# Four attention layers on one core: layer 1's transposed scores from split operands, maximum rows applied by two half-height products, and a new order of steps

**Profiler page.** One profiled execution on the slowest core, in us unless ns is written; L12 is line 12 of the kernel. 1 busy time (PEld: TensorE's weight loads), 2 busy tenths in 40 slices (PEclk: granted clock), 3 DMA queues, 4 the chain that ended last, 5 costly groups with the idle time before them and its releaser, 6 DMA issues.

```text
span 373.8 us, 4592 instructions
## 1 busy us (share of the span) xinstructions
PE 344.5 (92%) x1766; PEld 153.3 (41%) x1766; DVE 244.8 (65%) x323; ACT 191.3 (51%) x235; POOL 52.4 (14%) x36
## 2 busy tenths in 40 slices
PE   8968998999889997889999999997999999999995
PEld 5443232344334342443343444543443344645442
DVE  1799788777876758598866336984993053691063
ACT  3634677878664267845566536145236814514220
POOL 5000000000007500000000435022200002204800
PEclk9875899999999999999999999998999999999998
DMA  8000000000000000000000000000000000000002
GB/s 303 17 0 2 0 1 3 0 2 0 2 0 2 0 0 2 2 2 2 0 4 0 2 0 0 2 0 1 2 3 2 2 0 0 2 0 2 0 10 103
DMA packets 1460, 4.43 MB, mean 12 GB/s; under 512 B 192, under 2 KB 544, under 8 KB 1312
## 3 DMA queue, kind: packets, MB, share of 16 engines
q1 hardware_dynamic: 1440, 4.15, 3.0%
HBM read 2.99 MB, written 1.05 MB: 11 GB/s over the span
## 4 chain that ended last, share of the span: by engine, by line
PE 75%; DVE 14%; ACT 6%; issue 4%; ACTq 0%; DVEq 0%
PE attn_acc L961 13%; PE attn_acc L955 11%; PE products L926 7%; PE products L930 7%; PE products L915 5%; PE products L876 5%; PE products L842 4%; PE products L846 4%; PE products L920 4%; DVE neg_max L660 3%; DVE neg_max L663 3%; DVE neg_max L666 3%; ACT probs L538 3%; PE products L854 2%; PE products L1010 2%
## 5 line engine op out<-in xcount | busy, mean ns | idle before, releaser
L538 ACT ACTIVATE probs<-products 128x1024 f32<-128x1024 f32 x128 | 126.7, 1024 | 79.4 <-PE products L936 32.2
L663 DVE TENSOR_REDUCE neg_max<-products 128x2 f32<-128x1024 f32 x64 | 75.9, 1220 | 19.7 <-PE products L876 19.6
L961 PE MATMUL attn_acc<-probs,v 128*128 128x512 f32 x128 | 62.3, 607 | 0.0
L955 PE MATMUL attn_acc<-probs,v 128*32 128x512 f32 x384 | 51.1, 612 | 0.5 <-ACT probs L538 0.5
L392 POOL TENSOR_TENSOR prob_sum<-prob_sum,probs 128x1024 f32<-128x1024 f32 x16 | 37.6, 2351 | 69.7 <-ACT probs L538 68.6
L666 DVE TENSOR_REDUCE neg_max<-products 128x1 f32<-128x1024 f32 x32 | 37.6, 1219 | 7.4 <-PE products L881 5.3
L392 POOL TENSOR_TENSOR prob_sum<-probs 128x1024 f32<-128x1024 f32 x4 | 9.4, 2354 | 231.4 <-ACT probs L538 231.4
L660 DVE TENSOR_REDUCE neg_max<-products 128x4 f32<-128x1024 f32 x32 | 37.4, 1219 | 3.7 <-PE products L889 3.6
L961 PEld LDWEIGHTS attn_acc<-probs,v 128*128 128x128 f32 x128 | 22.6, 189 | 22.7 <-issue 19.8
L930 PE MATMUL products<-rows_a,rows_b 128*128 128x512 f32 x64 | 30.6, 600 | 0.5 <-DVE neg_max L666 0.4
L392 DVE TENSOR_TENSOR prob_sum<-prob_sum,probs 128x1024 f32<-128x1024 f32 x8 | 9.8, 1222 | 19.9 <-ACT probs L538 19.7
(11 more groups left out here) (138 smaller groups left out, 387.2 us busy)
## 6 DMA issues: line engine op xcount, KB each, us to landing
w<-w_rest SPq DMA_DIRECT2D x1, 1235.5 KB, 7.4
x<-x SPq DMA_DIRECT2D x2, 512.0 KB, 4.3
tmp<-row_selector SPq DMA_DIRECT2D x1, 512.0 KB, 8.2
y<-x SPq DMA_DIRECT2D x1, 512.0 KB, 2.6
y<-x SPq DMA_DIRECT2D x2, 256.0 KB, 2.0
w<-w_first SPq DMA_DIRECT2D x1, 147.0 KB, 2.3
rounded_a<-max_rows SPq DMA_DIRECT2D x8, 4.0 KB
rows_a<-max_rows SPq DMA_DIRECT2D x4, 2.0 KB
```

Source lines behind the costliest of these rows:

```text
L538: nc.scalar.activation(P[:, n % NP, :], slot(s), ACT.Exp, scale=SCALE[L]).then_inc(read_act, 1)
L663: nc.vector.tensor_reduce(out=m[:, 2 * t:2 * t + 2], in_=slot(s).rearrange("p (a n) -> p a n", a=2), op=ALU.max, axis=AX.X, negate=True).t ...
L955: mm = nc.tensor.matmul(acc[32 * j:32 * j + 32, h], lhs, P[:, b_no[q] % NP, halves[a]], start=t0 == 0 if L == 0 else t0 % 2 == 0, stop=t0 ...
L961: mm = nc.tensor.matmul(acc[:, h], V13[b][:, t0, :], P[:, b_no[q] % NP, h], start=t0 == first, stop=t0 == last)
```

**Timings so far.**

- time, median of 3 runs (range): 372.79 us (372.54 to 373.32)
- the profiled execution: its time; its span: 375.87 us; 373.8 us
- mean granted TensorE clock: 0.965
- PE busy: 344.5 us (92%), 1766 products
- DVE busy: 244.8 us (65%)
- ACT busy: 191.3 us (51%)
- POOL busy: 52.4 us (14%)

**Reference program.**

```python
# layer 0: 4 heads of depth 4, softmax over the queries
S = einsum('bhdn,bhdm->bhnm', Wq x + bq, Wk x + bk);  A = softmax(S, axis=-2)
x = gamma * (Wo (v A) + bo) + x
# layer 1: one head of depth 16, no scale
attn = softmax((Wq x + bq)^T (Wk x + bk), axis=2);  x = x + gamma * v attn^T
# layer 2: 8 heads of depth 16, keys and values from a 2x2 mean pool (256 points), group norms, softmax * v, projection
# layer 3: one head of depth 128, group norm, softmax(q k^T / sqrt(128)) v, output projection
```

**Modification.** Layer 1's q and k products now repeat the 16 rows of their weights eight times over the 128 rows. As in layer 0, ACT writes a signed rounded part to `HT` and DVE the sum of product, bias and `HT` to `RA` or `RB`, so that rows hold rounded parts and remainders in all four combinations. A and B of layer 1 both read `RA` and `RB`; `FA` and `FB` are no longer written in that layer. The B tile is a pair of 64-row float32r products and, since the maxima have no row in the operands any more, a second pair that adds them. `M3` (128 by 1024) is replaced by `MR` (128 by 512): the maxima of the first half of the queries in row 0, those of the second half in row 64; `max_picker` has ones in rows 0 and 64. In layers 1 and 3 the maxima are then added by a pair of 64-row products, `pick[rows, :]` by `MR[rows, :]`. One DMA in place of two lays down the maxima of layer 1, and PE waits for it behind the first pair of the first B tile and no longer ahead of it. `fold` gets two DVE operations of one column each (the signed biases). `ORDER` is new.

```diff
-        M3 = [sb(f"max3_rows{b}", [128, N], F32R) for b in range(B)]
+        MR = [sb(f"max_half_rows{b}", [128, HALF], F32R) for b in range(B)]
...
-                    elif L == 1:
-                        for h in range(2):
-                            row = WIDE * h + ONE
-                            sp.dma_start(FA[b][row:row + 1, halves[h]], ZR[4 * h:4 * h + 4, i, :]).then_inc(maxrows_in[b], 16)
...
-                        sp.dma_start(M3[b][0:1, :].bitcast(F32), ZR[0:8, i, :]).then_inc(maxrows_in[b], 16)
+                        sp.wait_ge(cleared, 13)
+                        sp.dma_start(MR[b][0:WIDE + 1:WIDE, :].bitcast(F32), ZR[0:8, i, :]).then_inc(maxrows_in[b], 16)
...
-                        if L == 0:
+                        if L in SPLIT:
                             lo = nc.vector.scalar_tensor_tensor(
-                                out=(RA if kind == "k" else RB)[b][:, h], in0=slot(s)[:, h], scalar=w("b0" + kind),
-                                in1=HT[:, split0.index(s) % 2, h].bitcast(F32), op0=ALU.add, op1=ALU.add)
+                                out=(RA if (kind, L) in (("k", 0), ("q", 1)) else RB)[b][:, h], in0=slot(s)[:, h],
+                                scalar=w(f"b{L}{kind}"), in1=HT[:, split.index(s) % 2, h].bitcast(F32), op0=ALU.add, op1=ALU.add)
...
-                    if t == 0 and L != 3:
+                    if t == 0 and L in (0, 2):
                         pe.wait_ge(maxrows_in[b], max_count(L, b, g))
...
-                            mm = nc.tensor.matmul(slot(s)[:, h], FB[b][rows, 128 * t:128 * (t + 1)], FA[b][rows, h],
-                                                  start=True, stop=True)
+                            nc.tensor.matmul(slot(s)[:, h], RB[b][rows, 128 * t:128 * (t + 1)], RA[b][rows, h],
+                                             start=True, stop=False)
...
+                    if L in (1, 3):
                         if t == 0:
-                            pe.wait_ge(cleared, 12)
+                            pe.wait_ge(cleared, 13)
                             pe.wait_ge(maxrows_in[b], max_count(L, b, g))
-                        for h in halves:
-                            mm = nc.tensor.matmul(slot(s)[:, h], pick[:, :], M3[b][:, h], start=False, stop=True)
+                        for i, h in enumerate(halves):
+                            rows = slice(WIDE * i, WIDE * i + WIDE)
+                            mm = nc.tensor.matmul(slot(s)[:, h], pick[rows, :], MR[b][rows, :], start=False, stop=True)
...
-    "NNVAANANAVAAAAATAAABAABABABAABPTBAABAPBABABAPBABBA"
+    "NNVAAAAANANAAVATAAAABABABABAABPTBABPABABAPBABPAPAB"
```

More of the change, by code:

```diff
@@ L39 @@
 RING = 3
-MAX_DMAS = {0: 1, 1: 2, 2: 1, 3: 1}
+MAX_DMAS = {0: 1, 1: 1, 2: 1, 3: 1}
+SPLIT = (0, 1)
 NP = 13
@@ L92 @@
 ORDER = (
-    "NNVAANANAVAAAAATAAABAABABABAABPTBAABAPBABABAPBABBA"
[L94 to L102, removed]
+    "NNVAAAAANANAAVATAAAABABABABAABPTBABPABABAPBAPABPAB"
+    "APBABTABAPBAPBABABPBATPPBABPABBPBAAPBABABPAPBABTBA"
+    "BPAVPABPPABEAEBBPBEBPBAAPNNTVABABAPBAABPAPBABABPTA"
+    "BAPBABAPAPBAPPAABPPABAPBAPAAPTPBABPABAPPPBBBPTPPBE"
+    "BPPBBEPBNPBBBNPPBPNNBPBABAPBAPAVAPAPAEAETNEBBABBAB"
+    "ANANBAPABAPABPTAAVAPAPBBBBAPABBABABETPPPEPBEBPBEYB"
+    "EPPPPNNPBPPNNBBPAAPAPAPPAABPPAPEAPVETNBNPBPNNNBAAA"
+    "APPVAPAABAAPTAPAPAABBABAPBABPTBBBPPPPBBBBBBBBEPPPP"
+    "PEEBEYEPNPNBBNNVAAPAAPAAPABAPPTPEPBBPBBBEPPBBBPPPP"
+    "PEPPPPPPEPPPP"
 )
@@ L185, in attention_layers @@
     full_no = {s: n for n, s in enumerate([s for s in half_no if s[:2] != ("k", 2)])}
-    split0 = [s for s in half_no if s[1] == 0]
+    split = [s for s in half_no if s[1] in SPLIT]
     top_no = number(("top",))
@@ L268, in attention_layers @@
         RT = sb("recip_rows", [128, 128], F32R)
-        lob = {k: sb(f"lo_bias_{k}", [128, 1]) for k in "kq"}
+        lob = {(L, k): sb(f"lo_bias{L}_{k}", [128, 1]) for L in SPLIT for k in "kq"}
         pick = sb("max_picker", [128, 128], F32R)
@@ L371, in x_upd_before @@
             return len([p for p in plan[:plan.index(s)] if p[0] == "bcast" and p[1] != 2])
-        q0_no = {s: n for n, s in enumerate([s for s in split0 if s[0] == "q"])}
+        q0_no = {s: n for n, s in enumerate([s for s in split if s[:2] == ("q", 0)])}
         def q0_parity(b, p):
@@ L448, in _ @@
                 nc.gpsimd.memset(V2[b][:, :, :, :, D2:D2 + 1], 1.0).then_inc(cleared, 1)
-            nc.gpsimd.memset(pick[0:1, :].bitcast(F32), 1.0).then_inc(cleared, 1)
+            for a in range(2):
+                pool.wait_ge(cleared, 11 + a)
+                nc.gpsimd.memset(pick[WIDE * a:WIDE * a + 1, :].bitcast(F32), 1.0).then_inc(cleared, 1)
             for s in plan:
@@ L526, in _ @@
                     zr = ZR[0:rows, i, :]
-                    nc.scalar.activation(zr.bitcast(F32R) if L in (0, 3) else zr, slot(s)[0:rows, 0:128],
+                    nc.scalar.activation(zr if L == 2 else zr.bitcast(F32R), slot(s)[0:rows, 0:128],
                                          ACT.Identity).then_inc(read_act, 1)
@@ L625, in _ @@
                             dve.wait_ge(act_copy, half_no[s] + 1)
-                        if L == 0:
+                        if L in SPLIT:
                             lo = nc.vector.scalar_tensor_tensor(
-                                out=(RA if kind == "k" else RB)[b][:, h], in0=slot(s)[:, h], scalar=w("b0" + kind),
-                                in1=HT[:, split0.index(s) % 2, h].bitcast(F32), op0=ALU.add, op1=ALU.add)
-                            if kind == "q" and h.start == 0:
+                                out=(RA if (kind, L) in (("k", 0), ("q", 1)) else RB)[b][:, h], in0=slot(s)[:, h],
+                                scalar=w(f"b{L}{kind}"), in1=HT[:, split.index(s) % 2, h].bitcast(F32), op0=ALU.add, op1=ALU.add)
+                            if (kind, L) == ("q", 0) and h.start == 0:
                                 lo.then_inc(q0_lo_half, 1)
@@ L1051, in rows0, with rows1 @@
         return z.reshape(128, -1)
-    def rows1(m, ones):
-        z = np.zeros((2, WIDE, m.shape[-1]), np.float32)
-        z[:, 0:D1] = m
-        if ones:
-            z[:, ONE] = 1
-        return z.reshape(128, -1)
+    def rows1(m):
+        return np.tile(m, (2 * WIDE // D1, 1))
     def rows2(m):
@@ L1067 @@
     s0q[:, D0:2 * D0] = s0q[:, 3 * D0:4 * D0] = -1
+    s1q, s1k = np.zeros((2, 2, 2, D1, 1), np.float32), np.zeros((2, 2, 2, D1, 1), np.float32)
+    s1q[:, 1] = -1
+    s1k[:, :, 1] = -1
     group_mask = np.zeros((2, 2, GROUP, 2), np.float32)
```

28 lines of the change are left out of this document (16 added, 12 removed), and 2 rows, old and new, of the table REST.

**Effect.** New time over old: 0.992, so faster.

| | before | changed |
|---|---|---|
| time, median (range) | 372.91 us (372.54 to 373.32) | 369.78 us (369.27 to 370.87) |
| ratio (95% interval) | | 0.992 (0.9895 to 0.9944) |
| the profiled execution: time; span | 375.87; 373.8 us | 369.77; 367.6 us |
| mean granted clock | 0.965 | 0.970 |
| PE; DVE; ACT; POOL busy | 344.5; 244.8; 191.3; 52.4 us | 339.6; 246.5; 192.3; 52.0 us |

The forecast was 3.6. The profiled execution of before lay 3.1 us over its median: in it the clock falls in layer 2's norm of batch b. Of the 84 executions of that kernel timed with the experiments, the 25 with the same mean clock of 0.965 take 375.6 to 376.2 us, the others 372.3 to 374.3. So the stages are compared here with a second profile of before (`before_again`, span 372.1).

A forecast was written before the change was run, and what follows sets the result against it. PE, with 75% of the chain, bounds the kernel where dense. Terms 0, -3.0, -1.1, -4.0, +2.7, +0.6, +1.2 sum to -3.6: profiled 375.87 to 372.3 us; less 3.1 over the median, 369.2; range 364.5 to 373.3.

The forecast's parts named there:

- the change of shape: PE going from 128-row to 64-row products and back, claimed to cost 0.43 us besides the pairs.
- stage 2: Layer 1, batch a: eight cheaper B tiles, less about 0.4 for the new order, -3.0 us on PE's path.
- The view that the prediction named: Sign: layer 1 of batch a, from its first B tile to its bcast, shorter by 3 us.
- Stage 3: Layer 1, batch b: only PE savings ahead of DVE's gapless work count, five B tiles, 2.1 us; middle taken, -1.1.
- the prediction's sign: Sign: `x` of batch b updated only about 1 us earlier, counted relative to layer 1's stage.
- Stage 4: Layer 2's norm, batch b: POOL's hold gone -2.1, B3a.1 no longer awaited -0.4, q at full clock -1.5; -4.0 us.
- the half clock: Layer 2's q product, batch b, slow after PE idles, partly at 1.2 GHz; full clock was to save 1.5 us.
- Stage 5: B3a.2 and B3a.3 move behind layer 2's q and first maxima of batch b, making PE the pace: +2.7 us.
- stage 6: Layer 2, batch b, tail: eight B tiles paced by ACT cost 1.3, less 0.7 for saved changes of shape; +0.6 us.
- stage 7: From B3a.4 to the end, layer 3's maxima: ten tiles at +0.17 and two at -0.26; +1.2 us.
- The first rival: The change of shape is hidden, layer 3 saving 4.1 us in place of +1.0: 364.1 us; chance 0.17.
- third rival: Slower: PE idles some 2 us before layer 2's norm product, batch b, and its clock falls: 375.7 us; chance 0.10.

The follow-up runs named there:

- the order alone: The kernel before with only the new `ORDER`, none of the code changes: 373.91 us, ratio 0.9982.
- the code alone: The changed kernel with the `ORDER` of before: 373.47 us, ratio 1.0004.
- 128-row maxima: The changed kernel, new order kept, with layer 3's maxima added by two 128-row products as before: 369.57 us, ratio 0.9882.
- the five tiles with the maxima first: The changed kernel, but five of layer 3's B tiles take their pair of maxima before the 128-row products: 369.51 us, ratio 0.9883.
- the zeros: Fifteen idle-time products of zeros on PE, added to the changed kernel, 370.97 us; to it with five tiles' maxima first, 370.00; with 128-row maxima, 371.31.

**Why the prediction was right.**

The mechanisms were right: the price of a pair, the change of shape that is not hidden, and the hold by POOL that the new order removes. Two stages were mis-sized and one loss was counted twice, and these errors cancel by luck.

*Layer 1's price and stage 2.* A pair behind a pair costs 0.23 us, where 0.21 to 0.22 was forecast. From layer 1's top of batch a to layer 2's norm product the changed kernel takes 37.43 us for 40.38, 2.9 less where 3.0 was forecast; but the order puts 0.6 more ahead of the top, so the stage as a whole gives 2.3. In the 37.43 are 0.64 us in which PE waits behind a DVE operation that POOL holds up (last section); the forecast had no such hold. The view that the prediction named, first B tile to bcast, shows 1.8 (28.75 for 30.54) and not 3, since the first B tile itself comes earlier and one more tile of layer 0 stands in that stretch.

*Stage 3, mis-sized.* "Five B tiles, 2.1", halved for waits, was -1.1; it measured -2.9. Between layer 1's top and layer 3's first A tile the trace of before has 32 records of L920, four a tile, so all eight tiles; the changed kernel has 14 of L923, two a tile, so seven. Five was a miscount: at the forecast price the eight tiles are worth 3.4. 2.7 came through (27.58 to 24.86), of which the order alone gives 0.7, as it moves work in and out of this stretch, and the code on top of it 2.0. That waits take most of it holds only with the old order, as the code alone shows. The part that DVE paces behind them did not get shorter, as forecast (14.26 us for the maxima before, 14.41 now). Counted from layer 1's top, the update of `x` of batch b begins 2.4 us earlier (40.64 for 43.01), where the prediction's sign was about 1.

*Stage 4, right in the hold, but with the half clock counted twice.* The hold (2.0 us) went, as worked out, and B3a.1's place gave another 0.3 ahead of the norm. The 1.5 for q at half clock is real against the first profile alone (8.21 to 6.52), since most executions of before don't have it. It was part of the 3.1 us by which that profile lay over the median, and the prediction took those 3.1 off as well. The Trainium skill, SBUF — State Buffer, section Who interferes with whom, has DVE and GpSimd take turns at a shared pair of ports; the 2.42 us beside POOL's 2.34, and 0.35 without it, agree.

*Stage 5, mis-sized.* +2.7 forecast, +0.8 measured, -0.1 ahead of the first maximum. The sum counted the tile that comes in and not the PV that leaves (0.86). It also priced B3a.2 and B3a.3 at 2.3 to 2.35 here, though by the prediction's own section on layer 3's maxima a 64-row step follows them and they save 0.26 each; against 128-row maxima in the same order they save 0.12 and 0.24.

*Stages 6 and 7.* +0.1 for +0.6, and +1.4 for +1.2. In stage 6 the order alone gives +0.4, and the pair of B3a.4 takes 0.2 off. The change of shape was priced at 0.43 from layers 0 and 1; the five tiles with the maxima first put it at 0.39 in layer 3, and the 128-row maxima at 1.2 us from layer 3's norm to the end. The first rival, hidden, is out. The Trainium skill, TensorEngine Tiling (Array Packing), section Tiling Modes, that a change of mode drains the engine, agrees with the 0.39.

*The clock.* The third rival's mechanism is there: in both profiles of the changed kernel one stretch at 1.2 GHz, behind the idle time at one norm of layer 2 or the other, at 1.3 to 1.4 us. The forecast had none of it in its sum. So against the second profile of before, without the start, the forecast was too dear by 1.8 in stage 3, 1.9 in stage 5 and 0.5 in stage 6, 4.2 in all; and too good by 1.9 in stage 4, 0.7 in stage 2, 0.2 in stage 7, and the 1.2 of the clock that it did not have, 4.0. These cancel, and that is luck: 3.6 forecast, 3.8 between the profiles, 3.1 and 3.6 between the medians. With the half clock's 1.5 taken once it would have been 370.7. The time came out closer than its terms.

**What to carry to other kernels.**

A cheaper product gives time only as far as the order has other work for the engine: layer 1's operands and pairs gave 2.3 us by the traces in the old order and 3.6 to 5.0 in the new. A time that doesn't move can hide two effects: the code alone gave nothing that the times can tell, as layer 3's pairs took back 1.6 of layer 1's 2.3. Where a profiled execution lies over the median, profile it again and see which rows change, before a term is read from those rows. Products of another tile height pay for the change of shape each time, here 0.39 to 0.43 us for a change and back, so they belong side by side.

**What was not expected of the hardware.**

One stretch at 1.2 GHz behind 42 us wandered over executions and orders: at 147.96, 245.16, 155.32 and 253.28 us in different profiles, at 1.3 to 1.7 us each. In the profile of the order without the code it lay at 146.37, where PE waited for the statistics, and cost nothing that shows: layer 2's norm to its first A tile took 10.81 us, as in the changed kernel's second profile. Every kernel with the new order had one in its profile, at one place or another, except those with the zeros.

The hold of DVE by POOL shows up elsewhere in the changed kernel too: in its first profile a fold of layer 0's maxima on DVE (L677) took 1.81 us at 115.73, beside a POOL sum that ran from 115.15 to 117.52. Before, the same fold took 0.29. All nine profiles with the new order or most of it have it, at 1.8 to 2.2 us, and it lies on the chain that ended last: the next maxima begin at 117.46, and PE stands idle 0.64 us for them ahead of the pair at 118.73. So the new order takes one hold away and puts a smaller one into layer 1 of batch a. At 342.70 the update of `x` of layer 3, batch a, took 3.20 us beside POOL sums, where it took 1.28 before; that one is not on the chain.
